# Maxima transposed later, the latent ahead of Q, and two steps moved from VectorE to ScalarE

## The chip, the cores and the metric

The kernel runs on one core of a Trainium2 chip. The metric is the device time of the whole program in microseconds, the median of several runs. Five engines work side by side, each in the order of its own instruction list, and wait for each other only through semaphores: TensorE (PE, with its weight loads shown apart as PEld), VectorE (DVE), ScalarE (ACT), GpSimd (POOL) and the queue that issues transfers (SP).

## The reference, cut to what matters

The input is x of 4 batches x 512 tokens x 256 channels, in 32-bit floats. One layer of a post-norm transformer with a latent for keys and values, and a feed-forward part of 8 experts, one of them for each token:

```python
q = x @ Wq; c_latent = x @ Wc; k = c_latent @ Wk; v = c_latent @ Wv     # 16 heads of 16
scores = where(causal, q k^T / 4, min); y = softmax(scores) v
x = layernorm(x + y @ Wo + bo)                                          # the first layer norm
route = sigmoid(x @ router_w)                                           # best expert per token
x = layernorm(x + max_prob * (silu(x @ gate_w[e]) * (x @ up_w[e])) @ down_w[e])
```

`_layernorm` subtracts the mean and divides by sqrt(variance + 1e-5).

## The kernel before, in words

**Batches and groups.** The attention works on one batch of 512 tokens at a time, and in it on four groups of four heads. A program step is a word such as `Q0` or `B3`. The lists `ORDER` (lines 74 to 82, one line per group) and `ORDER_LAST` (lines 85 to 92) say in which order the steps of a body come, and every engine goes through the same list and does its own part of each step. There is a `PROLOGUE`, a first body (batch 0), a loop over the middle body (batches 1 and 2), a last body (batch 3) and an `EPILOGUE`. What a body does is staggered: while the scores of group g are turned into weights, the scores of a later group are made for their maxima, and in groups 0 and 2 the q and k of the next batch are projected. In the first body the steps that belong to a batch before it are left out, among them the layer norm, the router and the scatter. Behind the epilogue a loop runs over 23 tiles of 128 tokens, each with one expert. It starts at about 253 us.

**Steps that matter here.**
- `Q0`, `Q1`, `K0`, `K1` (TensorE L638, L643) project half of the channels of q or k of the next batch. Their products are kept as three bf16 terms that add up to the 32-bit value. ScalarE copies the high term out of PSUM (L863), VectorE subtracts it into `rest` (L1048) and casts that to the middle term (L1051), GpSimd subtracts again and makes the low term in its step `QL` or `KL` (L1238). VectorE's next `rest` of the same half waits for the low term before it.
- `C` (L640) projects the latent. ScalarE copies its high part (L868), VectorE makes its low part (L1066). K0 needs both.
- `QS`, `KS`: SP writes the terms of one half to a buffer in DRAM, six writes for q and six for k (L447). `LD`: SP reads a group's stack of q and k back (L454), behind a wait until the writes have landed.
- `S0` to `S9` (L661, L663): scores of the group after next with queries on partitions. VectorE reduces each to row maxima (L1071 to L1078). At S9 it also splits the 16 maxima into three bf16 terms, a chain of four small operations (L1083 to L1086).
- `M`: TensorE turns these terms (L676), ScalarE copies them out (L892), and `MM`: SP moves them into the stack of q as extra rows (L462). B0 of the next group waits for that transfer.
- `B0` to `B9` (L692): scores of the group with keys on partitions, the maxima subtracted by those extra rows. ScalarE takes the exponential (L880); a B step waits for the exponential two before it. GpSimd clears what causality forbids after B3, B7 and B9 (L1214). `PV0` to `PV2` (L725) multiply with v.
- `OT`, `YT0`, `YT1`, `WO0`, `WO1`: the attention's output is turned, normalised, turned again and multiplied with Wo; `XB`: GpSimd adds the bias to x (L1261); `ST`: VectorE adds and takes mean and variance (L1101 to L1111).
- `RV`: GpSimd adds epsilon and takes the power -1/2 (L1268, L1269). `LN`: VectorE applies the norm, one instruction for each of four blocks of 128 tokens (L1116). `XN0`, `XN1` (L748) turn the result, `R0`, `R1` (L756) are the router, `RK` and `SC` rank and scatter the rows.
- `LW`, `DW`: SP loads expert weights.

**PSUM banks.** The steps in `UNITS` (line 125) take the four banks of `pa` in turn: a unit must wait until the unit four before it in the list has been read out. So each place in the list decides which reader a unit waits for.

**Wait counts.** GpSimd's chain of dependent operations is counted by `POOL_LINKS` per body, VectorE's by `DVE_LINKS`.

Of the kernel before, what the change touches and what calls it, by code (L numbers as in the profile page):

```python
# [71 lines left out]


ORDER = [
# [7 lines left out]
]  # L82


ORDER_LAST = [
# [6 lines left out]
]  # L92
OF_BEFORE = ("LR", "XB", "YT", "WO", "ST", "RV", "LN", "XN", "R", "RK", "SC")
# [8 lines left out]
def steps_of(first, last):  # L102

    order = []
    for g, line in enumerate(ORDER_LAST if last else ORDER):
        for name, _, u in items(line, g):
# [9 lines left out]
WEIGHT_ORDER = (1, 0, 2, 3, 4)  # L116
DIRECT = 2
PROLOGUE = (items("W1 W0 XS W2 C Q0 QL0 DQ0 K0 KL0 W3 Q1 QL1 DQ1 K1 KL1 DK0 DK1 W4 V0 V1 QS1 KS1 PL2", -3)
            + items("S0 S1 S2 S3 S4 S5 S6 S7 S8 S9", -2) + items("S0 S1 M MM PL3 S2 S3 S4 S5 S6 S7 S8 S9", -1))


EPILOGUE = items("PV1 PV2 F00 OT LR DW XB F10 YT0 YT1 F01 WO0 WO1 ST F11 RV LN F21 F02 "
# [24 lines left out]
def past(b, g):  # L147

    return b + (g == NG)
# [39 lines left out]

DVE_LINKS, POOL_LINKS = 28, 1


def kernel_program(nc, x, x_turned, Wq, Wc, Wk, Wv, Wo, bo, router_w, gate_w, up_w, down_w, out):
# [39 lines left out]
    with ctx:  # L235
        def sb(name, shape, dt=F32):
            return ctx.enter_context(nc.sbuf_tensor(name, shape, dt))
# [56 lines left out]
        stats = sb("stats", [P, TT, 6])  # L294
        mean_var = sb("mean_var", [P, TT, 2])
        rstd = sb("rstd", [P, TT])
        x1T = sb("x1T", [P, CC, T])
        route = sb("route", [P, TT, NE])
        pick = sb("pick", [P, TT, NE])
# [520 lines left out]
        def _(act):  # L820
# [28 lines left out]
                    inner_turned(*tile(pair, odd, -1))  # L849

            def run(b, order, const, per):
                for name, g, u, unit, units_ready in numbered(order, const):
                    G = b * NG + g
                    s = slot(unit or 0)
                    ready = units_ready + b * per
                    if name == "XS":
                        act.wait_ge(xT_in, projected(b, g) * 16 + 16)
                        nc.scalar.activation(xT[:, 0].bitcast(F32R), x_in[:], ACT.Copy).then_inc(xT_high, 1)
                    elif name in ("Q", "K"):
                        i = int(name == "K")  # L860
                        act.wait_ge(unit_ready, ready)
                        wait(act, parts_out[u], spilled(u, projected(b, g)))
                        nc.scalar.activation(parts[i][0][:, u, :], pa[:, s, :], ACT.Copy).then_inc(high_ready[u], 1)  # L863
                    elif name == "DK":
                        place_terms(act, 1, u)
                    elif name == "C":
                        act.wait_ge(unit_ready, ready)
                        nc.scalar.activation(cT[:, 0, 0].bitcast(F32R), pa[:, s, :], ACT.Copy).then_inc(cT_high, 1)  # L868
                    elif name == "V":
                        act.wait_ge(unit_ready, ready)  # L870
                        v4 = vv[:, :, 0:NH * VW].rearrange("p t (h d) -> p t h d", d=VW)
                        for t in range(2):
                            last = nc.scalar.activation(v4[:, 2 * u + t, :, 0:HS], pa[:, s, t * C:(t + 1) * C]
                                                        .rearrange("p (h d) -> p h d", d=HS), ACT.Copy)
                        last.then_inc(unit_read[s], 1)
                    elif name == "B":
                        act.wait_ge(scores_ready, G * BANKS + u + 1)

                        wait(act, pv_done, (G - 1) * 3 + (1 if u < 4 else 2 if u < 8 else 3))
                        nc.scalar.activation(probs[:, u, :], pb[:, u % 2, :], ACT.Exp, scale=SCORE_SCALE)\  # L880
                            .then_inc(exp_done, 1)
                    elif name == "PV" and u == 2:


                        act.wait_ge(pv_done, G * 3)
                        nc.scalar.activation(oT[:, (g - 1) % 2, :], pv[:, (g - 1) % 2, :], ACT.Copy)\
                            .then_inc(oT_ready, 1)
                    elif name == "M":
                        act.wait_ge(unit_ready, ready)
                        if g >= 0:  # L890
                            act.wait_ge(max_in[g % 2], b * 32 + g // 2 * 16 + 16)
                        nc.scalar.activation(maxT[:], pa[0:3 * GH * TT, s, 0:P // 2].bitcast(BF16), ACT.Copy)\  # L892
                            .then_inc(unit_read[s], 1)
                    elif name == "YT":
                        act.wait_ge(unit_ready, ready)
                        nc.scalar.activation(yT[:, 0, u].bitcast(F32R), pa[:, s, :], ACT.Copy).then_inc(yT_high, 1)
                    elif name == "XN":
                        act.wait_ge(unit_ready, ready)
                        nc.scalar.activation(x1T[:, u, :], pa[:, s, :], ACT.Copy)\
                            .then_inc(unit_read[s], 1)  # L900
                    elif name == "R":
                        act.wait_ge(unit_ready, ready)
                        nc.scalar.activation(route[:, 2 * u:2 * u + 2, :].rearrange("p t e -> p (t e)"), pa[:, s, 0:2 * NE],
                                             ACT.Exp, scale=-1.0)\
                            .then_inc(unit_read[s], 1)
                    elif name == "F0":
                        if u == 0:
                            rows_turned(0, 0)
                        first_step(*tile(0, 0, u), follows=u > 0)
                    elif name == "F1" and u < EARLY - 1:  # L910
                        rows_turned(*tile(0, 0, u + 1))
                    elif name == "FE":
                        inner_turned(*tile(0, 0, EARLY - 1))
# [25 lines left out]
        def _(dve):  # L939
# [97 lines left out]
            def run(b, order, const, per):  # L1037
                for name, g, u, unit, units_ready in numbered(order, const):
# [3 lines left out]
                    if name in ("Q", "K"):  # L1042
# [4 lines left out]
                        wait(dve, low_ready[u], two)  # L1047
                        V.tensor_tensor(rest[:, u, :], pa[:, s, :], parts[i][0][:, u, :], ALU.subtract)\  # L1048
                            .then_inc(unit_read[s], 1)
                        wait_read(dve, unit, b, per)  # L1050
                        V.tensor_copy(parts[i][1][:, u, :], rest[:, u, :]).then_inc(mid_ready[u], 1)  # L1051
                    elif name == "W":

                        w = projections[u][0]
# [49 lines left out]
                    elif name == "ST":  # L1104
# [5 lines left out]
                        for t in range(TT):  # L1110
                            last = V.bn_aggr(mean_var[:, t, :], stats[:, t, :])  # L1111
                        last.then_inc(var_ready, 1)
                    elif name == "LN":
                        dve.wait_ge(rstd_ready, past(b, g))
                        for t in range(TT):
                            last = V.tensor_scalar(xr[:, t, 0:C], xr[:, t, 0:C], mean_var[:, t, 0:1], rstd[:, t:t + 1],  # L1116
                                                   ALU.subtract, ALU.mult)
                        last.then_inc(x1_ready, 1)
                    elif name == "R" and u == 0:
                        first_half = unit  # L1120
                    elif name == "R":
# [69 lines left out]
        def _(pool):  # L1191
# [40 lines left out]
            def run(b, order, const, per):  # L1232
                for name, g, u in order:
# [30 lines left out]
                    elif name == "RV":  # L1264

                        pool.wait_ge(var_ready, past(b, g))
                        apart(pool)
                        chain.link(g_.tensor_scalar(rstd[:], mean_var[:, :, 1], EPS, None, ALU.add))  # L1268
                        g_.tensor_tensor(rstd[:], rstd[:], minus_half[:], ALU.pow).then_inc(rstd_ready, 1)  # L1269
                    elif name == "SC":  # L1270
                        if u == 0:
                            pool.wait_ge(dest_ready, past(b, g))
                            apart(pool)
                        g_.indirect_dma_start(out=rows_dram, out_offset=bass.IndirectOffsetOnAxis(dest_i[:, u:u + 1], 0),
                                              in_=xr[:, u, :], in_offset=None).then_inc(scattered, 16)
                    elif name == "F1" and u > 1:
                        finish(*tile(0, 0, u - 2))
                    elif name == "FE":
                        for k in range(-2, 0):
                            finish(*tile(0, 0, EARLY + k))  # L1280
# [36 lines left out]
```

## Time and profile before

| | |
|---|---|
| median of 3 runs | 411.54 us (411.13 to 416.93) |
| the profiled execution | 414.39 us |
| its span, first to last instruction | 412.6 us |
| TensorE busy | 360.5 us (87% of the span) |
| VectorE busy | 257.0 us (62%) |
| ScalarE busy | 170.7 us (41%) |
| GpSimd busy | 140.6 us (34%) |
| mean granted TensorE clock | 0.946 of full |

The page is one profiled execution. Busy time counts instructions that compute. In a timeline a row gives start, duration, engine, line, what it writes and reads, and in brackets how long the engine had been idle and what released it. The attention ends at about 253 us; its bodies of batches 1 and 2 start at about 88 and 142 us, the last at about 195.

### The profile page before, as it was taken

How to read it: one execution, taken by the hardware profiler on the slowest of the kernel's cores; microseconds unless marked ns; L12 is line 12 of the kernel's file. 1: busy time of each engine (PE TensorE's matmuls, PEld its weight loads, DVE VectorE, ACT ScalarE, POOL GpSimd, SP SyncE). 2: the span in 40 equal slices, each digit the busy share in tenths (PEclk: the TensorE clock that was granted, in tenths of full speed). 3: DMA queues.
4: the chain of work that ended last, by engine and by line, in shares of the span. 5: the costliest groups of instructions: out<-in, count | busy, mean ns of one | idle time of the engine just before them, and what ended most of it. 6: DMA issues, size and time to landing. Idle time of an engine off the chain costs nothing.

```text
span 412.6 us, 8400 instructions
## 1 busy us (share of the span) xinstructions
PE 360.5 (87%) x2290; PEld 218.6 (53%) x2291; DVE 257.0 (62%) x705; ACT 170.7 (41%) x329; POOL 140.6 (34%) x196
## 2 busy tenths in 40 slices
PE   1687897799898998999899967998899999999991
PEld 1554454356475565655365523774556566665651
DVE  5589684676998869986759670558533444343441
ACT  2212573466646676563564654252122221222220
POOL 2220530324533465250541262134512333233323
PEclk9978998999999999995899896999999999999998
DMA  5267157654656855567164348113211111111100
GB/s 158 76 224 212 50 160 211 196 181 131 202 143 209 257 167 178 154 192 212 59 179 136 124 153 274 33 27 132 88 53 33 42 45 37 42 47 39 35 2 0
DMA packets 37967, 50.47 MB, mean 122 GB/s; under 512 B 5424, under 2 KB 29107, under 8 KB 37939
## 3 DMA queue, kind: packets, MB, share of 16 engines
q1 hardware_dynamic: 34496, 44.68, 35.9%
q0 software_dynamic: 1872, 4.22, 2.9%
q10 hardware_dynamic: 1571, 1.23, 1.0%
q8 instruction: 14, 0.23, 0.2%
q14 instruction: 14, 0.11, 0.1%
HBM read 31.88 MB, written 17.33 MB: 119 GB/s over the span
## 4 chain that ended last, share of the span: by engine, by line
PE 65%; DVE 12%; issue 5%; DMA 5%; POOL 4%; ACT 4%; SPq 2%; POOLq 0%; DVEq 0%; ACTq 0%
PE pa L574 20%; PE pb L574 8%; PE pv L725 8%; PE pa L555 7%; PE pb L692 6%; PE pa L661 5%; PE pb L585 2%; DVE rest L1048 2%; DVE row_max L1078 2%; PE pa L663 2%; DMA x_in<-x_turned_dram 2%; SPq L447 2%; PE pa L732 1%; ACT probs L880 1%; POOL part L1238 1%
## 5 line engine op out<-in xcount | busy, mean ns | idle before, releaser
L880 ACT ACTIVATE probs<-pb 128x512 f32<-128x512 f32 x160 | 89.9, 596 | 47.8 <-PE pb L692 46.3
L1214 POOL TENSOR_SCALAR_AFFINE_SELECT probs<-probs 128x512 f32<-128x512 f32 x64 | 39.6, 636 | 97.1 <-ACT probs L880 97.0
L661 PE MATMUL pa<-down 96*128 96x256 bf16 (+3 forms) x256 | 67.9, 322 | 5.4 <-DMA down<-qk_stacks 2.9
L692 PE MATMUL pb<-down 99*128 99x512 bf16 (+3 forms) x256 | 60.4, 312 | 5.5 <-ACT probs L880 4.7
L663 PE MATMUL pa<-causal,ident_b 128*128 128x128 bf16 x256 | 51.1, 231 | 0.0
L725 PE MATMUL pv<-probs,vv 128*32 128x256 f32 (+3 forms) x512 | 45.9, 481 | 3.4 <-POOL probs L1214 3.4
L1228 POOL DMA_INDIRECT out_dram<-probs,zi x23 | 25.1, 1090 | 69.1 <-DVE probs L974 67.5
L574 PE MATMUL pa<-gate,probs 128*128 x92 | 45.4, 618 | 2.1 <-ACT probs L834 1.7
L949 DVE TENSOR_TENSOR probs<-pa,probs 128x512 f32<-128x512 f32 x23 | 15.9, 690 | 47.2 <-PE pa L574 42.1
L574 PE MATMUL pb<-down,probs 128*128 x184 | 43.8, 381 | 1.5 <-ACT probs L840 1.5
L1074 DVE TENSOR_REDUCE row_max<-pa 128x1 f32<-128x384 f32 x64 | 35.2, 550 | 14.2 <-PE pa L663 14.1
L574 PE MATMUL pa<-up,probs 128*128 x92 | 43.6, 596 | 0.1
L661 PEld LDWEIGHTS pa<-down 96*128 96x128 bf16 x256 | 26.6, 104 | 31.7 <-issue 13.4
L1078 DVE TENSOR_REDUCE row_max<-pa 128x1 f32<-128x512 f32 x64 | 40.5, 681 | 1.2 <-PE pa L663 1.1
L847 ACT ACTIVATE probs<-pa 128x512 f32<-128x512 f32 x23 | 13.7, 597 | 66.1 <-PE pa L574 66.1
L692 PEld LDWEIGHTS pb<-down 99*128 99x128 bf16 x256 | 20.5, 101 | 30.8 <-ACT probs L880 19.3
L574 PEld LDWEIGHTS pb<-down,probs 128*128 128x128 f32 x184 | 33.4, 191 | 6.5 <-issue 3.0
L1238 POOL TENSOR_TENSOR part<-rest,part 128x512 bf16<-128x512 f32 x16 | 18.6, 1163 | 40.6 <-DVE part L1051 40.6
L1071 DVE TENSOR_REDUCE row_max<-pa 128x2 f32<-128x512 f32 x32 | 21.0, 686 | 12.4 <-PE pa L663 11.7
L663 PEld LDWEIGHTS pa<-causal,ident_b 128*128 128x128 bf16 x256 | 26.7, 104 | 2.6 <-issue 0.6
L574 PEld LDWEIGHTS pa<-gate,probs 128*128 128x128 f32 x92 | 17.6, 196 | 15.5 <-issue 14.6
L725 PEld LDWEIGHTS pv<-probs,vv 128*32 128x32 f32 x512 | 13.9, 118 | 19.3 <-issue 14.9
(148 smaller groups left out, 503.4 us busy)
## 6 DMA issues: line engine op xcount, KB each, us to landing
qk_stacks<-part SPq DMA_DIRECT2D x84, 128.0 KB, 2.1
down<-qk_stacks SPq DMA_DIRECT2D x28, 384.0 KB, 4.9
gate<-L_ffn_gate_w_dram SPq DMA_DIRECT2D x8, 512.0 KB, 3.9
up<-L_ffn_up_w_dram SPq DMA_DIRECT2D x8, 512.0 KB, 6.2
down<-L_ffn_down_w_dram SPq DMA_DIRECT2D x8, 512.0 KB, 5.0
xs<-expert_rows SPq DMA_DIRECT2D x23, 129.0 KB, 2.1
x_in<-x_turned_dram SPq DMA_DIRECT2D x4, 512.0 KB, 6.7
xr<-L_attn_x_dram SPq DMA_DIRECT2D x4, 512.0 KB, 3.7
```

Source lines behind the costliest of these rows:

```text
L555: last = nc.tensor.matmul(dst, stationary[:, i, c, :].bitcast(F32R), moving[:, j, c, :].bitcast(F32R), start=(i, j, c) == terms[0], stop=( ...
L574: last = nc.tensor.matmul(dst, rows[:, c * P:(c + 1) * P], weights[:, bass.ds(expert, 1), c, :].rearrange("p o n -> p (o n)"), start=(c == ...
L661: nc.tensor.matmul(dst[:, 0:w], q_stack[0:KS, hh_, qt * P:w], k_stack[0:KS, hh_, 0:w], start=True, stop=False)
L663: return nc.tensor.matmul(dst[:, qt * P:w], ident_b[:], causal[:], start=False, stop=True)
L692: return nc.tensor.matmul(pb[:, u % 2, col:col + w], k_stack[0:KM, hh_, kt * P:(kt + 1) * P], q_stack[0:KM, hh_, kt * P:T], start=True, st ...
L725: last = nc.tensor.matmul(pv[32 * h:32 * h + 32, bank, kt * P:T], vv[:, kt, hh_ * VW:hh_ * VW + 32], moving, start=(kt == 0), stop=(kt == 2))
L880: nc.scalar.activation(probs[:, u, :], pb[:, u % 2, :], ACT.Exp, scale=SCORE_SCALE)\
L1074: V.tensor_reduce(row_max[:, u - 2, 2:3], pa[:, s, 0:3 * P], AX.X, ALU.max)
L1078: V.tensor_reduce(row_max[:, u - 6, 3:4], pa[:, s, :], AX.X, ALU.max).then_inc(unit_read[s], 1)
L1214: return g_.affine_select(out=view, in_=view, pattern=[[0, k] for k in blocks] + [[1, P]], compare_op=ALU.is_ge, fill=0.0, base=0, channel ...
L1228: g_.indirect_dma_start(out=out_rows, out_offset=bass.IndirectOffsetOnAxis(zi[:, odd:odd + 1], 0), in_=z[:, odd, :], in_offset=None, bound ...
L1238: g_.tensor_tensor(parts[i][2][:, u, :], rest[:, u, :], parts[i][1][:, u, :], ALU.subtract)\
```

## The change

In the order lists, `M MM` moves back within its group: in groups 0 and 1 of the looped bodies to behind B4, in group 2 to behind S2, in group 3 to behind RK; in the last body to behind S3, RV and B2; in the prologue to behind S3. `C` moves from behind S8 to behind B7, ahead of S7 and of Q0. `QL0` and `QS0` move to behind B9, `KL0` and `KS0` to the next group, behind S0, `QL1` to behind B4, and `K1` to ahead of B5. ScalarE makes the middle terms at the steps `QL` and `KL`, and applies the first layer norm as scale times x plus shift, with the shift, minus the mean times the reciprocal deviation, made by two new operations of GpSimd in `RV`. VectorE does neither any more. The whole diff:

```diff
--- before.py
+++ after.py
@@ -72,22 +72,22 @@
 
 
 ORDER = [
-    "LX B0 S0 B1 B2 PV1 PV2 B3 S1 M MM V0 LR V1 S2 S3 S4 LD XS B4 "
-    "PV0 B5 B6 OT S5 S6 B7 S7 B8 Q0 QL0 QS0 S8 C XB B9 S9 K0 LW KL0 KS0",
-    "B0 S0 B1 B2 S1 YT0 PV1 PV2 M MM YT1 LD S2 B3 S3 B4 OT S4 B5 "
+    "LX B0 S0 B1 B2 PV1 PV2 B3 S1 V0 LR V1 S2 S3 S4 LD XS B4 M MM "
+    "PV0 B5 B6 OT S5 S6 B7 C S7 B8 Q0 S8 XB B9 QL0 QS0 S9 K0 LW",
+    "B0 S0 KL0 KS0 B1 B2 S1 YT0 PV1 PV2 YT1 S2 B3 S3 B4 M MM LD OT S4 B5 "
     "B6 PV0 S5 B7 S6 B8 S7 B9 S8 S9 WO0 WO1 ST LW",
-    "B0 B1 PV1 PV2 M MM B2 RV S0 S1 B3 LD OT LN Q1 QL1 B4 S2 B5 QS1 K1 KL1 S3 S4 PV0 "
+    "B0 B1 PV1 PV2 B2 RV S0 S1 B3 LD OT LN Q1 B4 QL1 S2 M MM K1 B5 QS1 KL1 S3 S4 PV0 "
     "S5 KS1 B6 S6 LW B7 XN0 XN1 B8 S7 B9 S8 R0 S9 R1",
-    "B0 M B1 MM PV1 PV2 S0 B2 S1 B3 RK LD OT S2 S3 LW SC0 B4 B5 PV0 B6 B7 S4 S5 S6 S7 B8 SC1 B9 S8 SC2 S9 SC3",
+    "B0 B1 PV1 PV2 S0 B2 S1 B3 RK M MM LD OT S2 S3 LW SC0 B4 B5 PV0 B6 B7 S4 S5 S6 S7 B8 SC1 B9 S8 SC2 S9 SC3",
 ]
 
 
 ORDER_LAST = [
-    "S0 S1 B0 B1 M S2 B2 PV1 PV2 B3 MM V0 LR LD V1 S3 B4 OT PV0 S4 "
+    "S0 S1 B0 B1 S2 B2 PV1 PV2 B3 V0 LR LD V1 S3 M MM B4 OT PV0 S4 "
     "XB YT0 S5 B5 YT1 B6 B7 S6 B8 S7 B9 S8 S9 WO0 WO1 ST LW",
-    "B0 B1 M B2 S0 MM DW B3 S1 PV1 PV2 RV S2 S3 LN B4 S4 B5 PV0 OT "
+    "B0 B1 B2 S0 DW B3 S1 PV1 PV2 RV M MM S2 S3 LN B4 S4 B5 PV0 OT "
     "S5 B6 S6 B7 B8 XN0 XN1 S7 S8 S9 LW B9 R0 R1",
-    "B0 M B1 B2 MM DW PV1 PV2 B3 RK B4 OT B5 SC0 B6 SC1 B7 SC2 B8 PV0 LW B9 SC3",
+    "B0 B1 B2 M MM DW PV1 PV2 B3 RK B4 OT B5 SC0 B6 SC1 B7 SC2 B8 PV0 LW B9 SC3",
     "LW TE B0 B1 LT PV1 PV2 DW B2 B3 OT B4 B5 PV0 B6 B7 B8 B9",
 ]
 OF_BEFORE = ("LR", "XB", "YT", "WO", "ST", "RV", "LN", "XN", "R", "RK", "SC")
@@ -116,7 +116,7 @@
 WEIGHT_ORDER = (1, 0, 2, 3, 4)
 DIRECT = 2
 PROLOGUE = (items("W1 W0 XS W2 C Q0 QL0 DQ0 K0 KL0 W3 Q1 QL1 DQ1 K1 KL1 DK0 DK1 W4 V0 V1 QS1 KS1 PL2", -3)
-            + items("S0 S1 S2 S3 S4 S5 S6 S7 S8 S9", -2) + items("S0 S1 M MM PL3 S2 S3 S4 S5 S6 S7 S8 S9", -1))
+            + items("S0 S1 S2 S3 S4 S5 S6 S7 S8 S9", -2) + items("S0 S1 S2 S3 M MM PL3 S4 S5 S6 S7 S8 S9", -1))
 
 
 EPILOGUE = items("PV1 PV2 F00 OT LR DW XB F10 YT0 YT1 F01 WO0 WO1 ST F11 RV LN F21 F02 "
@@ -189,7 +189,7 @@
 
 
 
-DVE_LINKS, POOL_LINKS = 28, 1
+DVE_LINKS, POOL_LINKS = 28, 2
 
 
 def kernel_program(nc, x, x_turned, Wq, Wc, Wk, Wv, Wo, bo, router_w, gate_w, up_w, down_w, out):
@@ -294,6 +294,7 @@
         stats = sb("stats", [P, TT, 6])
         mean_var = sb("mean_var", [P, TT, 2])
         rstd = sb("rstd", [P, TT])
+        shift = sb("shift", [P, TT])
         x1T = sb("x1T", [P, CC, T])
         route = sb("route", [P, TT, NE])
         pick = sb("pick", [P, TT, NE])
@@ -849,7 +850,10 @@
                     inner_turned(*tile(pair, odd, -1))
 
             def run(b, order, const, per):
+                split = {}
                 for name, g, u, unit, units_ready in numbered(order, const):
+                    if name in ("Q", "K"):
+                        split[name, u] = unit
                     G = b * NG + g
                     s = slot(unit or 0)
                     ready = units_ready + b * per
@@ -861,6 +865,16 @@
                         act.wait_ge(unit_ready, ready)
                         wait(act, parts_out[u], spilled(u, projected(b, g)))
                         nc.scalar.activation(parts[i][0][:, u, :], pa[:, s, :], ACT.Copy).then_inc(high_ready[u], 1)
+                    elif name in ("QL", "KL"):
+                        i = int(name == "KL")
+                        wait_read(act, split[name[0], u], b, per)
+                        nc.scalar.activation(parts[i][1][:, u, :], rest[:, u, :], ACT.Copy).then_inc(mid_ready[u], 1)
+                    elif name == "LN":
+                        act.wait_ge(rstd_ready, past(b, g))
+                        for t in range(TT):
+                            last = nc.scalar.activation(xr[:, t, 0:C], xr[:, t, 0:C], ACT.Identity,
+                                                        bias=shift[:, t:t + 1], scale=rstd[:, t:t + 1])
+                        last.then_inc(x1_ready, 1)
                     elif name == "DK":
                         place_terms(act, 1, u)
                     elif name == "C":
@@ -1047,8 +1061,6 @@
                         wait(dve, low_ready[u], two)
                         V.tensor_tensor(rest[:, u, :], pa[:, s, :], parts[i][0][:, u, :], ALU.subtract)\
                             .then_inc(unit_read[s], 1)
-                        wait_read(dve, unit, b, per)
-                        V.tensor_copy(parts[i][1][:, u, :], rest[:, u, :]).then_inc(mid_ready[u], 1)
                     elif name == "W":
 
                         w = projections[u][0]
@@ -1110,12 +1122,6 @@
                         for t in range(TT):
                             last = V.bn_aggr(mean_var[:, t, :], stats[:, t, :])
                         last.then_inc(var_ready, 1)
-                    elif name == "LN":
-                        dve.wait_ge(rstd_ready, past(b, g))
-                        for t in range(TT):
-                            last = V.tensor_scalar(xr[:, t, 0:C], xr[:, t, 0:C], mean_var[:, t, 0:1], rstd[:, t:t + 1],
-                                                   ALU.subtract, ALU.mult)
-                        last.then_inc(x1_ready, 1)
                     elif name == "R" and u == 0:
                         first_half = unit
                     elif name == "R":
@@ -1265,8 +1271,10 @@
 
                         pool.wait_ge(var_ready, past(b, g))
                         apart(pool)
+                        g_.tensor_scalar(shift[:], mean_var[:, :, 0], -1.0, None, ALU.mult)
                         chain.link(g_.tensor_scalar(rstd[:], mean_var[:, :, 1], EPS, None, ALU.add))
-                        g_.tensor_tensor(rstd[:], rstd[:], minus_half[:], ALU.pow).then_inc(rstd_ready, 1)
+                        chain.link(g_.tensor_tensor(rstd[:], rstd[:], minus_half[:], ALU.pow))
+                        g_.tensor_tensor(shift[:], shift[:], rstd[:], ALU.mult).then_inc(rstd_ready, 1)
                     elif name == "SC":
                         if u == 0:
                             pool.wait_ge(dest_ready, past(b, g))
```

## Rows read from the trace of the kernel before

**Rows 1.** Busy time by stage: window, length, engines (instructions), granted clock, DMA share, GB/s.
```profile
88.00:142.00 54.00, 51.27 (x457) 32.15 (x454) 46.79 (x122) 33.34 (x65) 21.73 (x26) 1.00 0.57 172
```

**Rows 2.** Waits of the matmul queue: us in total, times, longest.
```profile
PE pa L676 <- DVE max_parts L1086: 6.6, 5, 2.6
```

**Rows 3.** Timeline of TensorE, the M steps: start, us; idle before in brackets.
```profile
32.32 0.22 PE L676 MATMUL pa<-ident_b,max_parts 128*48 128x128 bf16 x1 [1.57 <-DVE max_parts L1086]
...
79.61 0.22 PE L676 MATMUL pa<-ident_b,max_parts 128*48 128x128 bf16 x1 [2.60 <-DVE max_parts L1086]
...
133.98 0.21 PE L676 MATMUL pa<-ident_b,max_parts 128*48 128x128 bf16 x1 [0.64 <-DVE max_parts L1086]
...
203.56 0.22 PE L676 MATMUL pa<-ident_b,max_parts 128*48 128x128 bf16 x1 [1.17 <-DVE max_parts L1086]
```

**Rows 4.** Timeline of SP and TensorE: spills of batch 0, the stack loads, and S0.
```profile
48.04 3.84 SPq L447 DMA_DIRECT2D qk_stacks<-part  x6
...
60.80 0.82 SPq L454 DMA_DIRECT2D down<-qk_stacks  x2
...
65.95 0.27 PE L661 MATMUL pa<-down 96*128 96x256 bf16 x1 [2.44 <-DMA down<-qk_stacks]
...
114.32 0.80 SPq L454 DMA_DIRECT2D down<-qk_stacks  x2
```

**Rows 5.** Timeline of batch 1, the end of group 0 and group 1.
```profile
104.16 2.19 POOL L1261 TENSOR_TENSOR xr<-xr,bias 128x1024 f32<-128x1024 f32 x1
...
104.34 0.96 PE L555 MATMUL pa<-cT,wk 128*128 128x512 f32 x3 [1.03 <-DVE cT L1066]
...
104.92 1.45 DVE L1083 TENSOR_SCALAR max_parts<-row_max 128x16 bf16<-128x16 f32 x1
...
110.94 0.61 PE L732 MATMUL pa<-ident,oT 128*128 128x128 f32 x4
```

**Rows 6.** Groups of instructions by line: busy us, mean ns, idle before.
```profile
L863 ACT ACTIVATE part<-pa 128x512 bf16<-128x512 f32 x16 | 9.6, 597 | 14.1 <-PE pa L555 13.8
...
L1051 DVE CAST part<-rest 128x512 bf16<-128x512 f32 x16 | 6.8, 427 | 0.5
...
L1116 DVE TENSOR_SCALAR xr<-xr,mean_var,rstd 128x256 f32<-128x256 f32 x16 | 5.5, 409 | 1.0 <-POOL rstd L1269 1.0
```

**Rows 7.** Timeline of ScalarE: four copies and four exponentials in a row.
```profile
94.44 1.37 ACT L873 ACTIVATE vv<-pa 128x256 f32<-128x256 f32 x4 [0.48 <-PE pa L555]
...
213.71 2.18 ACT L880 ACTIVATE probs<-pb 128x512 f32<-128x512 f32 x4
```

**Rows 8.** Timeline of batch 1, group 2, around the layer norm.
```profile
121.31 0.24 POOL L1268 TENSOR_SCALAR rstd<-mean_var 128x4 f32<-128x4 f32 x1 [4.75 <-DVE mean_var L1111]
...
123.62 0.60 ACT L863 ACTIVATE part<-pa 128x512 bf16<-128x512 f32 x1 [1.23 <-PE pa L555]
...
126.85 0.69 DVE L1048 TENSOR_TENSOR rest<-pa,part 128x512 f32<-128x512 f32 x1 [0.68 <-POOL part L1238]
...
128.72 1.32 PE L748 MATMUL pa<-ident,xr 128*128 128x128 f32 x8 [0.46 <-DVE row_max L1075]
```

**Rows 9.** Busy time by stage, the stretches at half clock (columns as rows 1).
```profile
81.00:84.40 3.40, 3.40 (x28) 1.87 (x17) 1.21 (x2) 1.28 (x3) 0.00 (x0) 0.50 0.96 291
...
187.00:197.00 10.00, 9.56 (x70) 5.32 (x74) 6.22 (x24) 3.83 (x8) 1.74 (x2) 0.50 0.75 203
...
203.90:207.30 3.40, 3.40 (x29) 1.34 (x27) 1.52 (x4) 0.78 (x2) 0.96 (x1) 0.50 0.26 86
```

**Rows 10.** Timeline of the last body and the epilogue, around the layer norm.
```profile
222.24 1.04 POOL L1269 TENSOR_TENSOR rstd<-rstd,minus_half 128x4 f32<-128x4 f32 x1
...
225.65 0.38 PE L692 MATMUL pb<-down 99*128 99x384 bf16 x2
...
269.45 1.05 POOL L1269 TENSOR_TENSOR rstd<-rstd,minus_half 128x4 f32<-128x4 f32 x1
...
272.06 1.07 PE L748 MATMUL pa<-ident,xr 128*128 128x128 f32 x8
```

## The prediction

> **What bounds the kernel now.** I read the busy time by stage first, then the waits of the matmul queue, and then the merged timeline, which says when each wait fell. In the looped body of batch 1 TensorE is busy 51.3 of 54 us and VectorE 46.8 [rows 1]. So TensorE's queue is the bound, with VectorE close behind it, and a change can only take away what is left between matmuls. The change aims at three kinds of gap. The transpose of the maxima (step M) waits 6.6 us in all for VectorE's split of them [rows 2]: five waits, of which [rows 3] shows four (the fifth repeats the third, one batch later). K0 waits for the latent's low part, 1.03 us in batch 1 [rows 5], and the same twice more. And S0 of group 2 in the first body waits 2.44 us for a stack [rows 4]. Removing all of these whole would give some 12 us.
>
> **M later.** A wait of M is saved where TensorE has other work that VectorE's lag does not hold. In the prologue (1.57 us) it has none: VectorE's reductions pace the S units, and M, now four banks behind S0, must wait until S0 is read, some 0.7 us later than before. Its 12 KB go behind a stack load that was issued ahead of them, so I price this at nothing (0.7 if that cover is gone). In the first body (2.60), in groups 3 of the loop (0.64 twice) and in the last body (1.17) the B and PV steps that now stand ahead of M need only exponentials and masks that are done, so all of it goes: -2.6, -1.3, -1.2. The maxima are wanted at the next group's B0, at least half a group later, even with the load that SP now issues ahead of MM in groups 0 and 2. In groups 1 and 3 the stack load stands behind the later MM instead; in group 1 SP is still busy with the spills then, and in group 3 the stack is wanted only in the next body.
>
> **Latent ahead of Q.** C now takes the place of Q0, so its ScalarE copy and VectorE subtraction pass while Q0 multiplies, and K0 has no wait: -1.03, and the 0.4 us of B2 behind it. But look at what is late next. ScalarE's new step KL0 stands between B0 and B1 and waits for VectorE's rest of K0, which stands behind S9 and the maxima's chain. Walked with the durations of [rows 5, 6] for batch 1: rest of K0 ends at 106.7 instead of 108.1, KL0 at 107.3, then B1, B2, YT0, oT and YT1 follow each other on ScalarE until 110.05, YT1's low part on VectorE until 110.75. The bank of OT is YT1's now, so OT starts at 110.75 where it started at 110.94 [rows 5]. Of 1.4 us, 0.2 are left, in each of the two looped batches.
>
> **The spills.** In the first body the loss is plain. SP issues six writes for Q0 in 3.84 us, then a weight load, then six for K0, without a pause, from the moment Q0's high part is there (48.04), and the stack load that S0 waits for can go only when they have landed (60.80) [rows 4]. Q0 now comes behind C, S7 and B8: its high part is there at 49.9. The lows (ScalarE's middle after B9, then GpSimd's 1.16) are ready before SP gets to them. So the whole chain moves by **+1.85**, and the K0 gain of this batch dies in the longer wait of S0. In the loop the same load is issued at 114.32 [rows 4] and its S0 comes at 120.7; here the two stood 5.2 us apart, so 1.2 are to spare, and SP's shift there is about 0.6: no cost.
>
> **Middle terms.** Sixteen casts of 0.43 leave VectorE, sixteen copies of 0.60 come to ScalarE [rows 6]. GpSimd's low part starts 0.17 later for it, VectorE's next reduction 0.43 earlier. In the first body's group 2 this gives -0.3 by the time of M.
>
> **The layer norm.** VectorE's four of 0.41 [rows 6] become four on ScalarE, with a scale and a shift from memory. The cheapest row is the four 128x256 copies, 1.37 us; the dearest I allow is four of 128x512, 2.18 [rows 7]. Nothing in the trace has per-partition operands, so I take the middle, 1.8. The Trainium skill (ScalarE: Activation LUTs, What ACT_TABLE_LOAD costs) says that each such pointer operand adds about 93 ns and that neighbours overlap by as much; by it the four are an estimated 2.06 us, and each insert below grows by 0.26. Ahead of it GpSimd has two more operations of about 0.24 (the size of its 128x4 add [rows 8]; the dear end is the pow's 1.05 [rows 10]) and two links: rstd comes 0.6 later. In batch 1: 123.3 instead of 122.7, the norm ends at 125.1, and Q1's high copy behind it, which began at 123.62, begins 1.5 later [rows 8]. VectorE, which used that time for the norm, now stands still. Q1's low, and with it the rest of K1 that began at 126.85, is 1.4 later; the cast behind it is gone, so the bank that XN0 waits for is free 0.95 later than at 128.72 [rows 8]: **+0.95** in each looped batch. In the last body the exponential of B4 stands behind the norm: rstd 223.9, norm until 225.7, exponential until 226.3, and B6, at 225.65 before, follows: **+0.65**. In the epilogue rstd comes at 271.1 and the norm ends at 272.9, where the transposes began at 272.06 [rows 10]: **+0.85**.
>
> **Sum.** First body +1.85 - 2.6 - 0.3 = -1.05. Each looped batch -0.2 + 0.95 - 0.65 = +0.1. Last body -1.2 + 0.65 = -0.5. Epilogue +0.85. Together -0.5 us. To this comes the clock. TensorE was granted 0.50 of its clock, the lower of its two levels (1.2 of 2.4 GHz), in 81.0 to 84.4, right behind the first body's wait for M, and in 203.9 to 207.3, behind the last body's [rows 9]. A stretch of 3.4 us at half the clock gives back at most 1.7 at the full one; for the first I count 1.1, since ScalarE and VectorE pace a part of it. With the waits gone I expect one of the two stretches to go, but which is open: -1.4. In all **-1.9**. The profiled execution took 414.39 us (span 412.6, 1.8 around it); it stands 2.85 above the median of 411.54. The sum applied to its own time gives 412.5; to the median, **409.6**.
>
> **Rivals.** *The clock decides more than the waits.* Besides those two stretches there are 10 us at half clock at 187 to 197 [rows 9], in batch 2, where batch 1 had none. If the denser queue keeps all of them at the full level, 2.8 and up to 5 us come back besides the sum: 411.5 - 0.5 - 7.8 = 403.2. Against it: TensorE was hardly idle ahead of the long one, so nothing in the change reaches it for certain, and the runs shown may mostly lack it. Chance 0.15.
> *VectorE was the bound after all.* It loses 16 x 0.43 + 16 x 0.35 = 12.5 us of pitch, and 87% busy in the loop is near the limit. If the copies are as good as hidden on ScalarE and the inserts cost nothing, the norms and casts count in every group 2 (some 2.2 us a batch) with the M waits: 411.5 - 5.1 - 2.2 x 2 = 402. Against it: in group 2 VectorE waits for GpSimd's low of Q1 already (0.68 us [rows 8]), and that chain gets longer. Chance 0.10.
> *ScalarE's queue becomes the late one* (the slower side). Its place is the two new waits, KL0 and QL1, with the exponentials queued behind. The price: in batch 1 the maxima's first operation took 1.45 us instead of 0.17 while GpSimd added the bias (2.19) [rows 5]. By my walk the bias now runs before it; if it still falls on it, the rest of K0 and all that ScalarE holds behind KL0 are 1.3 later, in each looped batch. With the pow's price for the new multiply (0.8) and 2.18 for the norm (0.4) at four norms that is 2.6 + 4.8 = 7.4. If the two half-clock stretches stay and a new gap draws a third (1.7), it ends at 411.5 - 0.5 + 7.4 + 1.7 = 420. ScalarE decides as soon as it reaches B1 later than the matmuls behind B3 are ready, which in my walk is 1.3 us away. Chance 0.12, half of it over 2%.
> The skill's page on SBUF (SBUF — State Buffer, section SBUF: two separate sides) says that VectorE and GpSimd share a port pair which one of them holds for a whole instruction; by it the 1.45 is that lock, and this rival hangs on where the bias falls.
> *The change does not do what it says*: M or C would wait at the new place just as long. Then the costs are left, 1.85 + 1.9 + 0.65 + 0.85 less the 0.7 of K0 and the casts, +4.5: 416. Chance 0.05.
>
> **How the numbers follow.** The forecast has 0.58: 409.6, its own range 406 to 413. Over 2% (8.2 us), about what a measurement of this kernel can tell from no change, are below 403.3 or above 419.8. Faster by that: about half of the first two rivals, 0.12. Slower: 0.07. Within: 0.81. The range leaves a tenth out at each end: 402.5 to 416.
>
> **What would show it.** Right: no wait of M behind the prologue; K0 without a wait; OT of group 1 waiting for its bank; S0 of group 2 in the first body waiting 4 us or more for the stack; Q1's high copy 2 us behind its matmul; XN0 later against K1 by a microsecond. Wrong: the norm's activations over 0.6 us each, bias and maxima overlapping in the loop, new waits of TensorE for exponentials in groups 1 and 2, or half-clock stretches in other places than before.

## The result and the profile after

The changed kernel takes 426.57 us (median; 423.94 to 433.25) against 411.34 us before in the same job: 1.039 times as long, 95% interval 1.031 to 1.047, some 16 us by the ratio and 15 by the medians. The forecast was 409.6 with a range up to 416. The profiled execution took 425.37 us, its span is 423.6. Some executions of each kernel are a few us longer at a lower granted clock, and the ratios leave these out while the medians count them.

In the page's first part TensorE's busy time is what it was, 360.5 us. All of the 11.0 us between the two profiled spans (412.6 and 423.6) is time in which it waits:

```profile
PE 360.5 (85%) x2290; PEld 219.0 (52%) x2291; DVE 241.4 (57%) x673; ACT 184.3 (44%) x361; POOL 142.6 (34%) x204
```

The waits of the matmul queue name the work (us in total, times, longest), to be held against [rows 2]:

```profile
PE pa L662 <- DMA down<-qk_stacks: 11.6, 4, 3.6
...
PE pa L662 <- DMA down<-part: 7.6, 1, 7.6
PE pb L693 <- ACT probs L894: 6.3, 13, 0.8
PE pa L662 <- DVE rest L1062: 2.7, 2, 1.4
```

There are three things to see here. First, no wait for `max_parts` is left, which was 6.6 us, and K0 has no wait either. But M itself now waits for a bank: 0.92 us in the prologue, and in group 1 of the looped bodies 0.58 and 0.34, with OT behind it:

```profile
119.26 0.22 PE L677 MATMUL pa<-ident_b,max_parts 128*48 128x128 bf16 x1 [0.58 <-DVE yT L1078]
...
120.05 0.66 PE L733 MATMUL pa<-ident,oT 128*128 128x128 f32 x4 [0.57 <-DVE yT L1078]
```

Second, score steps (L662) now wait 7.6 us once for a directly placed stack, a wait that the kernel before did not have, and 11.6 us in four places for stacks read back, where it was 2.9 us in two (2.44 of it at the place of [rows 4]). Third, in group 2, where the layer norm is applied, a score step waits for `rest`, 1.35 and 1.38 us in the two looped bodies; that is the delay of Q1.

**The first new wait: ScalarE's queue in the prologue.** The stacks of groups 0 and 1 are not spilled in batch 0 but placed directly, twelve transfers by SP and twelve by ScalarE (`DQ0`, `DQ1` and `DK0`, `DK1` in `PROLOGUE`, which call `place_terms`). In the timeline of the kernel before these are issued at

```profile
16.57 7.98 ACTq L425 DMA_DIRECT2D down<-part  x12
```

and in the changed kernel (ScalarE, then TensorE):

```profile
20.20 0.63 ACT L871 ACTIVATE part<-rest 128x512 bf16<-128x512 f32 x1 [0.76 <-DVE rest L1062]
20.74 0.58 ACT L867 ACTIVATE part<-pa 128x512 bf16<-128x512 f32 x1
22.89 0.63 ACT L871 ACTIVATE part<-rest 128x512 bf16<-128x512 f32 x1 [1.57 <-DVE rest L1062]
22.94 7.80 ACTq L426 DMA_DIRECT2D down<-part  x12
...
28.71 0.37 PE L662 MATMUL pa<-down 96*128 96x256 bf16 x1 [7.63 <-DMA down<-part]
```

Four middle terms now stand in ScalarE's queue ahead of the transfers, each behind VectorE's `rest`. The `rest` of K0 and of K1, the second and the fourth, waits in its turn for GpSimd's low term of the same half. The transfers start 6.4 us later, the first S unit waits, and the copy of v behind them ends later too (32.0 instead of 25.8).

**The second: SP's queue in group 2.** In the changed kernel's batch 1 (SP, then TensorE):

```profile
136.79 0.82 SPq L463 DMA_DIRECT2D down<-maxT  x1
137.89 9.16 SPq L448 DMA_DIRECT2D qk_stacks<-part  x12
...
148.95 0.82 SPq L455 DMA_DIRECT2D down<-qk_stacks  x2
...
155.83 0.28 PE L662 MATMUL pa<-down 96*128 96x256 bf16 x1 [2.39 <-DMA down<-qk_stacks]
```

Q1's high term was ready at 135.2, but SP stood at `MM`, which had moved ahead of `QS1`, and `MM` waits for M's copy, which ScalarE makes only behind the layer norm, Q1 and `QL1`. The twelve writes begin 2.7 us after they could. Counted from the first exponential of the group they begin at 9.7 us (128.21 and 137.89), in the kernel before at 5.6 (118.84 and 124.44). The load that follows them lands too late for S0 of the next body, and this comes three times. In the kernel before that S0 did not wait; it stood 7.7 us behind its load (135.65, 143.37), here it stands 6.9 behind.

**The third: the norm on ScalarE.** Timeline of ScalarE and TensorE in batch 1, against [rows 8]:

```profile
132.66 2.08 ACT L875 ACTIVATE xr<-xr,shift,rstd 128x256 f32<-128x256 f32 x4 [1.06 <-POOL shift L1277]
134.64 0.57 ACT L867 ACTIVATE part<-pa 128x512 bf16<-128x512 f32 x1
...
136.00 0.34 PE L662 MATMUL pa<-down 96*128 96x384 bf16 x1 [1.35 <-DVE rest L1062]
...
139.36 1.31 PE L749 MATMUL pa<-ident,xr 128*128 128x128 f32 x8
```

The line at 136.00 is S3, which takes the bank of Q1 and so waits for Q1's `rest`. XN0 (139.36) has no wait of its own left, but comes 9.5 us behind S0 of its group (129.90), where it was 8.0 before (120.69 and 128.72).

### The profile page after: what moved, and what is told of

Read it like the earlier page. It is cut to its first block, busy times and chain, and to the rows that moved or that the text cites. A ratio compares the mean times of both kernels' runs of the same rounds, so it can differ in the third digit from the quotient of the medians.

```text
span 423.6 us, 8414 instructions
## 1 busy us (share of the span) xinstructions
PE 360.5 (85%) x2290; PEld 219.0 (52%) x2291; DVE 241.4 (57%) x673; ACT 184.3 (44%) x361; POOL 142.6 (34%) x204
## 4 chain that ended last, share of the span: by engine, by line
PE 62%; DMA 8%; DVE 7%; ACT 7%; issue 5%; SPq 4%; POOL 3%; ACTq 2%; POOLq 0%; DVEq 0%
PE pa L575 18%; PE pa L556 8%; PE pb L575 8%; PE pv L726 7%; PE pb L693 6%; PE pa L662 5%; DMA down<-qk_stacks 5%; SPq L448 3%; PE pb L586 2%; PE pa L664 2%; ACT probs L894 2%; ACTq L426 2%; PE pa L733 2%; ACT xr L875 1%; DMA qk_stacks<-part 1%
## 5 line engine op out<-in xcount | busy, mean ns | idle before, releaser
L662 PE MATMUL pa<-down 96*128 96x256 bf16 (+3 forms) x256 | 68.9, 328 | 24.1 <-DMA down<-qk_stacks 11.6
L662 PEld LDWEIGHTS pa<-down 96*128 96x128 bf16 x256 | 27.1, 106 | 49.6 <-issue 26.9
L664 PE MATMUL pa<-causal,ident_b 128*128 128x128 bf16 x256 | 52.0, 234 | 0.0
L575 PE MATMUL pa<-gate,probs 128*128 x92 | 43.6, 596 | 2.3 <-ACT probs L835 1.8
```

What stands on the lines that cost most here:

```text
L575: last = nc.tensor.matmul(dst, rows[:, c * P:(c + 1) * P], weights[:, bass.ds(expert, 1), c, :].rearrange("p o n -> p (o n)"), start=(c == ...
L662: nc.tensor.matmul(dst[:, 0:w], q_stack[0:KS, hh_, qt * P:w], k_stack[0:KS, hh_, 0:w], start=True, stop=False)
L664: return nc.tensor.matmul(dst[:, qt * P:w], ident_b[:], causal[:], start=False, stop=True)
```

## The experiments

Times are medians; ratios are against the kernel before in the same job, with their 95% intervals. I compare ratios, since the kernel before itself reads 411.3 to 413.5 from job to job. A difference of two ratios from different jobs is given without an interval of its own.

**e1_prologue_dve.** VectorE makes the middle terms in the prologue, ScalarE in the bodies:

```diff
-                    elif name in ("QL", "KL"):
+                    elif name in ("QL", "KL") and order is not PROLOGUE:
...
+                        if order is PROLOGUE:
+                            wait_read(dve, unit, b, per)
+                            V.tensor_copy(parts[i][1][:, u, :], rest[:, u, :]).then_inc(mid_ready[u], 1)
```

> The changed kernel (426.6 us) with one step undone: in the prologue alone VectorE makes the middle terms again. Theory A (ScalarE's queue in the prologue): ScalarE issues twelve of the stack transfers there, and with the middle terms in its queue it starts them at 22.9 us instead of 16.6. Then B0 of the first body comes some 6 us earlier (its exponential at 37.6 instead of 43.8) and the time falls to about 419. Rival (the prologue's lateness is made up by the waits for stacks in the bodies, which come from the batches themselves): the time stays within 2 us of 426.6.

Measured 423.31 us, 1.024 (1.017 to 1.032), after 1.039. ScalarE issues its transfers at 16.58 again, and the first exponential starts at 38.05 instead of 43.77, as theory A said. But the whole gains less than those 5.7 us, and it is not the 419 that was expected: by B3 of batch 1 the trace (of an execution of 426.17 us) is 3.8 ahead, and the wait for that body's stack has grown from 3.0 to 4.7. The prologue's delay is real and in part covered by the stacks' delay behind it; the size in time alone is not settled by these two intervals, which touch. The pair e4 and e5 below repeats it.

**e2_order_only and e3_engines_only.** The order lists of the changed kernel with the engines of before, and the reverse.

> The kernel before with the changed order lists alone; VectorE makes middle terms and the layer norm. Theory A (most of the loss is ScalarE's, in the prologue and in group 2): no loss in the prologue, M waits gone (about -4), the transfer of the maxima stands ahead of Q1's spill in SP's queue, so the stack for group 0 of the next body is late by 1 to 2 us three times: 409 to 414. Rival (the order is the cause: SP's queue and the banks): 418 or more.

> The changed kernel with the order lists of before: ScalarE makes middle terms and the layer norm, M, C and the low terms stand where they stood. Theory A: +6.2 of the prologue, some 1.5 us in group 2 of each loop body and as much in the stack waits behind them, M waits as before: 420 to 426. Rival (the order is the cause): 411 to 415.

Measured: order alone 409.96 us, 0.995 (0.991 to 0.998), a small gain; engines alone 429.75 us, 1.044 (1.039 to 1.049), slower still than expected. The rival of both falls: the order is not the cause by itself, and with the moved work the loss is there under either order. With the old one the trace of e3 has other waits: 12.0 us for exponentials, up to 3.3 at a time. There `KL0` stands right behind K0, and ScalarE waits in it 2.3 us for VectorE's `rest` of K0 before it can take the next exponential. Whether the new order saves anything beside the moved work is open (1.039 and 1.044, with intervals that overlap).

**e4_mm_behind_qs.** One word moved in SP's list of the changed kernel, group 2:

```diff
-"... LN Q1 B4 QL1 S2 M MM K1 B5 QS1 KL1 S3 ..."
+"... LN Q1 B4 QL1 S2 M K1 B5 QS1 MM KL1 S3 ..."
```

> The changed kernel with the transfer of the maxima in group 2 of the looped bodies put behind the spill of Q1 in SP's list (M itself stays). Theory A2 (the waits of S0 in group 0, 2.4 to 3.0 us three times, come in part from SP waiting for the late M before it spills Q1): SP starts the spills about 1.5 us earlier, as soon as Q1's high term is there, and the waits shrink by as much each: 421 to 423. Rival (the high term of Q1 itself is late, SP waits for that anyway, or the load is slow because the transfers of the next body crowd it): within 1.5 us of 426.6.

Measured 416.23 us, 1.013 (1.008 to 1.017): 2.6% back, 10 to 11 us, twice what theory A2 expected. SP's timeline and S0 in batch 1:

```profile
130.13 4.37 SPq L448 DMA_DIRECT2D qk_stacks<-part  x6
134.60 0.81 SPq L463 DMA_DIRECT2D down<-maxT  x1
135.67 4.35 SPq L448 DMA_DIRECT2D qk_stacks<-part  x6
...
149.56 0.28 PE L662 MATMUL pa<-down 96*128 96x256 bf16 x1 [0.74 <-DMA down<-qk_stacks]
```

The writes begin 2.1 us earlier against the group's first exponential. S0's wait is 0.74 where it was 2.39; over the kernel the stack waits fall from 11.6 to 6.2 us, but B0 of a group now waits 2.7 us in two places for the maxima's transfer, which it did not before; one of them, 1.27 us at 82.69, stands behind the moved `MM`. So the waits alone do not add up to the gain. Here are these waits and the busy times in e4:

```profile
PE pa L662 <- DMA down<-qk_stacks: 6.2, 4, 2.6
...
PE pb L693 <- DMA down<-maxT: 2.7, 2, 1.4
```

```profile
PE 352.2 (85%) x2290; PEld 214.9 (52%) x2291; DVE 241.6 (58%) x673; ACT 184.2 (44%) x361; POOL 142.7 (34%) x204
```

The granted clock differs too: the changed kernel's profiled execution had TensorE at 0.50 in 57 us of all, this one in 38. The stretch from 95.2 to 102.0, which began inside the wait that ended at 96.25 (2.97 us), is among those that went. How much is the clock's stays open, for two readings disagree. In the two profiled executions (spans 423.6 and 414.0) TensorE's busy time is 8.3 us less and its idle time only 1.3. Yet two executions with the same mean granted clock (0.955 and 0.956) took 423.94 and 415.80 us, 8.1 apart.

**e5 to e8: both edits, and the moved work one piece at a time.** e5 is the changed kernel with both edits. e6 is e2 with e4's word moved, so all of VectorE's work is VectorE's. e7 adds the norm on ScalarE to e6, e8 the middle terms in the bodies.

> The changed kernel with both earlier edits: middle terms on VectorE in the prologue, and the transfer of the maxima behind the spill of Q1. Theory A2 (these two queues hold most of the loss and act one after the other): 416.2 less about 5 to 6 of the prologue, 410 to 412, no slower than the kernel before. Rival (the earlier start of the first body is eaten by its own stack wait, as the first edit's 3 us instead of 6 hints): 413 to 415.

> The changed order lists alone, all of VectorE's work on VectorE, and the transfer of the maxima behind the spill of Q1. Theory A2: the stack waits of order alone (9.5 us in the trace of e2_order_only) shrink by some 2 us each in three bodies; 404 to 407, faster than the kernel before by over 1%. Rival (without the late Q1 the maxima were through before Q1's high term anyway): 409 to 410, as order alone.

> As e6_order_mm, but ScalarE applies the first layer norm (GpSimd makes the shift). Theory B (the norm ahead of Q1 is what costs in group 2, 0.6 us later rstd and 2.1 us of ScalarE): +3 to +4 against e6_order_mm, and the spill of Q1 starts 1.5 us later in each looped body. Rival (the middle terms cost it): +1 or less.

> As e6_order_mm, but ScalarE makes the middle terms in the bodies (not in the prologue); the norm stays on VectorE. Theory B: +1 to +2 against e6_order_mm, since VectorE gains 0.43 for each 0.17 that the low term is later. Rival (the new waits KL0 and QL1 with the exponentials behind them are the cost): +3 or more, with new waits of TensorE for exponentials in groups 1 and 2.

| | median us | ratio | 95% |
|---|---|---|---|
| e6: order, MM behind QS1 | 406.29 | 0.985 | 0.979 to 0.990 |
| e8: e6 + middle terms on ScalarE | 408.12 | 0.990 | 0.987 to 0.994 |
| e7: e6 + norm on ScalarE | 413.38 | 1.0005 | 0.996 to 1.005 |
| e5: both on ScalarE | 413.21 | 1.0005 | 0.997 to 1.004 |

e6 beats both kernels, by as much as was expected, but not by the mechanism that was expected: its stack waits are 8.6 us in all against 9.5 in e2. Only the first of the three S0 waits shrank (3.73 to 1.62), the other two stayed, and that of the first body grew (2.35 to 3.53). The same word of SP's list that was worth 2.6% in e4 is worth 1.0% here (e2 to e6), where M's copy does not stand behind the norm.

The norm costs 1.6% (6.5 us), more than the 3 to 4 us expected; the middle terms 0.5% by themselves, within the intervals' reach of nothing, and nothing beside the norm. In the trace of e8 TensorE waits more for exponentials than in e6 (7.1 us against 4.3), as its rival said, and less for stacks (5.6 against 8.6). Against e4, e5 shows the prologue once more: 1.013 to 1.0005, some 5 us by the ratios, 3 by the medians; it came out where its rival stood, not at 410 to 412. Read as a chain, the ratios go from 0.985 (e6) over 1.0005 (the moved work, e5) and 1.013 (the prologue, e4) to 1.039 (`MM`, the changed kernel). So prologue, `MM` and norm account for the loss, and the order's own gain stands against them.

Where the norm's cost falls can be read from the exponentials of the two profiled executions: from B3 of group 2 to B0 of group 3 e7 takes 12.7 and 13.4 us in the looped bodies where e6 takes 11.7 and 11.8; the last body's group 1 takes 0.8 more; what follows the last exponential 1.4 more. That is 4.8 us. The two executions as wholes are 2.9 us apart, since other stretches of e7 were shorter.

**e9_m_only and e10_c_only.** The kernel before with only M (and `MM` behind `QS1`) moved, and with only the latent, Q and the low terms moved.

> The kernel before with M alone moved (the maxima's transfer behind the spill of Q1 in group 2); C, Q, the low terms and all of VectorE's work as before. Theory C (the gain of e6_order_mm is M's, and the latent ahead of Q costs more by the late spill of the first body than K0's wait was worth): 403 to 406, as fast as e6_order_mm (406.3) or up to 2 us faster. Rival (the latent ahead of Q is worth its 1 us a batch): 408 or more.

> The kernel before with the latent ahead of Q and the low terms moved, M and its transfer as before. Theory C: K0's wait gone, the stack wait of the first body 1.9 us longer: 412 to 414. Rival: 409 to 411.

Measured 406.57 us, 0.989 (0.984 to 0.993), and 415.01 us, 1.0105 (1.003 to 1.018), both somewhat above the expected range. The gain of the order comes with M alone; the latent ahead of Q gains nothing. Whether it costs anything is open. The ratio of e10 says 1%; its median lies 0.4% above the 413.45 of the kernel before in that job; and e6, which moves the latent besides M, is no slower than e9. Nor does the trace show theory C's price: S0 of group 2 in the first body waits 2.47 us, where it was 2.44. It comes 0.8 us later against the first exponential, though SP's writes for it begin 2.4 later. The waits of the matmul queue in e10, where K0's has gone:

```profile
PE pa L676 <- DVE max_parts L1086: 6.3, 5, 2.6
...
PE pa L661 <- DMA down<-qk_stacks: 4.0, 3, 2.5
```

**e11_norm_behind_q and e12_norm_plain.** Both are e7. In e11 the norm stands behind Q1 and B4 in the looped bodies (`OT Q1 B4 LN QL1 S2`). In e12 the four activations are plain copies in place: scale and shift are left out of the computation.

> As e7_norm_scalar (413.4), but in the looped bodies the norm stands on ScalarE behind Q1's high term and B4's exponential. Theory D (the norm costs because Q1's high term, the middle and low terms and the spill wait behind rstd and four long activations): the spill starts 2 us earlier, the two looped bodies get back about 1 us each: 410 to 411.5. Rival (the cost is ScalarE's time itself, or the later router): 413 or more.

> As e7_norm_scalar, but the four activations of the norm are plain copies in place: scale and shift are left out of the computation, the wait for them stays. Theory E (a scale and a shift from memory cost 0.19 us an activation, 0.7 us a norm): the four take 1.4 us instead of 2.1, and the time falls by 1.5 to 3 us. Rival (the wait for rstd and shift in ScalarE's queue is all of it): within 1 us of e7_norm_scalar.

e11: 410.72 us, 0.9995 (0.994 to 1.006). Against the first exponential of its group the spill begins 1.3 and 1.8 us earlier in the looped bodies, where 2 was expected, and the stretch around group 2 gets 0.5 and 1.3 us shorter in the traces. But in time the ratio is e7's. It stays open whether the place in the queue is worth anything; the median (2.7 us lower) says so, the ratio does not.

e12: 409.17 us, 0.991 (0.987 to 0.996), against 1.0005: 0.9%, 3.7 us, more than the 1.5 to 3 expected, with intervals that just do not meet. The norm's instructions of the changed kernel (from the groups by line) and of e12 (from the view of the line, shortest, median and longest ns):

```profile
L875 ACT ACTIVATE xr<-xr,shift,rstd 128x256 f32<-128x256 f32 x16 | 8.3, 590 | 5.5 <-POOL shift L1277 5.5
```

```profile
L868 ACT ACTIVATE xr<-xr x16: 398/400/420, 125.1 to 271.5; 128x256 f32<-128x256 f32 x16
```

Scale and shift from memory cost 0.19 us an activation, as theory E said (the function also changes from Identity to Copy; the two are not separated). The four of a norm take 1.34 us instead of 2.08. Four norms make 3.0 us of it, most of what the time shows.

## Why the prediction was wrong

- **Middle terms: the step that failed first.** The prediction counted sixteen casts, of which four are the prologue's, and gave them one price, -0.3 in the first body. It had no term for the prologue, where ScalarE's queue holds twelve transfers behind the casts it took over. They cost 6.4 us at the start of these transfers, 5.7 at the first exponential, and in the end 3 us by the medians and 5 to 6 by the ratios (e1, e5). In the bodies a copy took 0.63 us on ScalarE, not 0.60.
- **M later: the saving was right, the price was not.** No wait for `max_parts` is left in the bodies, as walked, and e9 shows that this is worth 1.1%. In group 1 of the looped bodies M got a new wait of 0.58 and 0.34 us for a bank, which the walk did not have. The step said that the moved `MM` costs nothing, "the load that SP now issues ahead of MM" included, and for group 3 that "the stack is wanted only in the next body". It looked at what was now ahead of `MM`, and not at what stood behind it in group 2: the spill of Q1. And the next body's first S unit comes only some 7 us behind that load. e4 puts the miss at 2.6%, clock included, the largest single one.
- **The spills.** In the first body the chain was right and its size was not: SP's writes began 2.3 us later against the first exponential (+1.85 said), but S0 of group 2 came only 1.2 later (0.8 in e10). It waited 3.63, where 4 or more was said. For the loop the prediction looked at group 1's load only. The load of group 0's stack for the next body stood 7.7 us ahead of its S0 in the kernel before, without a wait. The writes ahead of it moved 4.1 us, and S0 waited 2.39 to 2.97.
- **Latent ahead of Q.** K0's wait vanished and OT waited for its bank (0.57 us) as walked, at 120.05. From OT of group 0 to OT of group 1 it became 0.6 and 0.4 longer in the two looped bodies, where 0.2 shorter was forecast. The latent is not the reason: in e10, with it alone, the stretch is 0.2 shorter in both bodies, as forecast. It comes with ScalarE's middle terms: e8 takes 13.6 us for it where e6 takes 12.9. The walk had KL0 in ScalarE's queue there and sized its effect too small.
- **The layer norm.** The mechanism was right, a late Q1 behind the norm, but the term was too small, and the wait fell on S3, for Q1's own bank, not on XN0 behind the `rest` of K1. The four activations took 2.08 us, not 1.8. The Trainium skill (ScalarE: Activation LUTs, What ACT_TABLE_LOAD costs) adds about 93 ns for each such operand, by which the prediction had an estimated 2.06; the trace agrees to 0.02. XN0 came 1.4 later against S0 of the group, not 0.95; the last body's group 1 became 1.0 longer than before, not 0.65; the epilogue takes 1.4 more in e7 than in e6, not 0.85. The norm costs in all 4.8 us in the traces of e6 and e7 and 6.5 in time, against 3.4 forecast. GpSimd's new multiply took 0.20 us, at the cheap end.
- **The clock** went the other way. The two stretches behind the waits of M are gone, and so is the one at 187 to 197, but four others came with the four stack waits, and in all TensorE was at 0.50 for 57 us where it was 47 (below).
- **The rivals.** The bias no longer fell on the maxima's chain, whose first operation took at most 0.70 us instead of 1.58, so the slower rival failed by its mechanism though its side came true. ScalarE's queue was the late one, but through the transfers behind its middle terms in the prologue and through the norm ahead of Q1. The waits for exponentials grew only from 4.7 to 6.3 us. SP's queue, the largest miss, was in no rival. The chance of 0.07 for slower was too low: in the queues of ScalarE and SP only single stretches had been walked.

## What to carry to other kernels

When a step moves to another engine or another place, list for every queue what stands behind it until the next long wait, transfers first, in the prologue as well as in the loop; here one word in SP's list was worth 2.6%, and the time that VectorE was spared was worth nothing. An engine that issues transfers was a poor home here for work that waits for two other engines. And undo the moved pieces one by one before giving up a change: its M part alone, with that word put right, is about 1% faster than the kernel before (0.984 to 0.993).

## What the runs showed of the hardware

- The work that was moved took longer on ScalarE than on VectorE: a 128x256 instruction with scale and shift from memory 590 ns against 409 [rows 6], four of them 2.08 us against 1.38; a 128x512 copy from f32 to bf16 630 ns against 427 [rows 6].
- A transfer issued from ScalarE's queue occupied it for about 0.65 us (twelve in 7.80); no new copy or exponential began in that time, and the page of the profile counts it as idle.
- Many stretches at the lower clock level stood close to long waits. Those in the changed kernel's bodies at 74.7, 95.2, 156.6 and 214.7 us began between 1.1 us before and 1.4 us after the end of a stack wait (3.63, 2.97, 2.39 and 2.60 us long). The 10 us of the kernel before at 187 to 197 had only a wait of 0.63 near their start. The changed kernel's prologue, busy time by stage (window, length, busy time of PE, PEld, DVE, ACT, POOL, granted clock, DMA share, GB/s):

```profile
20.10:37.20 17.10, 8.11 (x45) 5.32 (x44) 7.95 (x18) 2.96 (x7) 2.58 (x3) 0.50 0.69 207
```

TensorE had waited 7.63 us in it. In all it was at 0.50 for 57 us in the changed kernel, 47 before, 34 in e6. How much of each difference in time is the wait and how much the clock behind it is not told apart by these runs.
